# Additive attention with all biases on VectorE and three tanh buffers, blocked du with transposes, and a depthwise convolution on 64x64 tiles

**Trace summary.** The page is one execution under the profiler, slowest core; times in us unless marked ns, Lnnn a source line. Parts: engine busy times, 40 slices in busy tenths (PEclk is TensorE's granted clock), DMA queues, the critical chain, the costliest instruction groups (busy, mean ns, idle before and its releaser), DMA issues. The chain is left out here.

```text
span 18025.1 us, 718816 instructions
## 1 busy us (share of the span) xinstructions
PE 15012.2 (83%) x323012; PEld 8219.5 (46%) x323012; DVE 13619.0 (76%) x14016; ACT 13995.2 (78%) x23911; POOL 10867.5 (60%) x5044
## 2 busy tenths in 40 slices
PE   8888998777898898777888899877798889877777
PEld 4554554333554555333455455433355455533333
DVE  8997998445998899643899799844599889964333
ACT  5775997996775889799577689799677588979933
POOL 7995998002997899300799599800299789930000
PEclk9999999888999999988999999988899999998887
DMA  1221222000221222000122122200022122200033
GB/s 52 62 62 48 75 76 64 1 1 25 62 62 49 68 72 77 25 1 3 54 60 62 49 74 77 63 1 1 25 61 62 50 67 73 78 25 1 5 118 126
DMA packets 489934, 909.32 MB, mean 50 GB/s; under 512 B 87060, under 2 KB 93862, under 8 KB 483256
## 3 DMA queue, kind: packets, MB, share of 16 engines
q1 hardware_dynamic: 486840, 863.21, 16.1%
HBM read 656.30 MB, written 38.80 MB: 39 GB/s over the span
## 5 line engine op out<-in xcount | busy, mean ns | idle before, releaser
L716 POOL TENSOR_TENSOR arena<-xT,arena 128x1024 f32<-128x1024 f32 x4096 | 9608.0, 2400 | 278.1 <-DVE xT L613 215.1
L613 DVE TENSOR_TENSOR_SCAN xT<-arena,ps 128x512 f32<-128x512 f32 x7168 | 8595.1, 1262 | 342.9 <-issue 230.1
L537 ACT ACTIVATE arena<-arena,na 128x512 f32<-128x512 f32 x8192 | 5707.1, 716 | 1953.9 <-DVE xT L613 1920.8
L392 PEld LDWEIGHTS ps<-arena 64*64 64x64 f32 x262144 | 4352.3, 138 | 3909.0 <-DVE xT L613 2441.2
L392 PE MATMUL ps<-arena 64*64 64x64 f32 x262144 | 4916.2, 225 | 1059.3 <-DVE xT L613 979.3
L414 PE MATMUL ps<-arena,pair 128*64 128x512 f32 x16384 | 4291.0, 624 | 17.4 <-POOL arena L716 17.4
L1281 POOL TENSOR_SCALAR_AFFINE_SELECT arena<-arena 128x128 f32<-128x128 f32 x128 | 49.3, 385 | 4345.3 <-ACT arena L1204 4345.3
L1176 PE MATMUL ps<-arena,w2pick 128*32 128x512 f32 (+3 forms) x13824 | 1811.0, 667 | 932.9 <-ACT arena L1204 785.1
L1219 ACT ACTIVATE arena<-VY,arena 128x2048 f32<-128x2048 f32 (+41 forms) x1536 | 2073.3, 1423 | 110.6 <-PE ps L1176 108.3
L1260 DVE COPY arena<-ps 128x512 f32<-128x512 f32 (+2 forms) x576 | 356.1, 644 | 1836.4 <-PE ps L1152 1836.4
L1176 PEld LDWEIGHTS ps<-arena,w2pick 128*32 128x32 f32 x13824 | 438.8, 125 | 2188.1 <-issue 929.5
(11 more groups left out here) (228 smaller groups left out, 12198.4 us busy)
## 6 DMA issues: line engine op xcount, KB each, us to landing
arena<-c_rows_dram SPq DMA_DIRECT2D x4096, 128.0 KB, 2.9
arena<-arena SPq DMA_DIRECT2D x640, 256.0 KB
arena<-in_u_dram SPq DMA_DIRECT2D x64, 1024.0 KB, 7.3
residual_dram<-xT SPq DMA_DIRECT2D x10, 2048.0 KB, 6.7
xT<-residual_dram SPq DMA_DIRECT2D x48, 256.0 KB, 5.5
xT<-in_xT_dram SPq DMA_DIRECT2D x4, 2048.0 KB, 8.0
xT<-in_xT_dram SPq DMA_DIRECT2D x32, 256.0 KB, 5.3
xT<-residual_dram SPq DMA_DIRECT2D x4, 2048.0 KB, 7.9
```

What stands on the lines that cost most here:

```text
L392: m = e.matmul(b[HP * x:HP * x + HP, u, at:at + HP], duT[HP * r:HP * r + HP, it % 2, j, g * HP:g * HP + HP], D[HP * r:HP * r + HP, 2 * q + ...
L537: e.activation(decay[:, j % NA, :], turned(d) if st.turn_b else d, ACT.Exp, scale=w["na"][:, st.kw, g, q:q + 1]).then_inc(a_ready, 1)
L613: e.tensor_tensor_scan(H[:, 2 * (i % NHS) + h, :], decay[:, j % NA, :], b_pair(i)[:, h, :], first, ALU.mult, ALU.add).then_inc(scan_done, 1)
L716: e.tensor_tensor(G[:, 2 * (i % NGS):2 * (i % NGS) + 2, :], H[:, 2 * (i % NHS):2 * (i % NHS) + 2, :], c.to_broadcast([P, 2, T]), ALU.mult) ...
```

**Old kernel.**

| what | value |
|---|---|
| median time | 18033.1 us |
| the profiled execution's own time, and its span | 18027.1 us, 18025.1 us |
| busy: PE, DVE, ACT, POOL | 15012.2, 13619.0, 13995.2, 10867.5 us |
| granted clock of TensorE, mean | 0.934 of full speed |
| tanh of groups 0 and 2 (L1219), all images | 1536 instructions, 2073.3 us busy, 110.6 us idle before them |
| tanh of groups 1 and 3 (L1214), all images | 384 instructions, 938.2 + 938.1 us busy, no idle before them |
| bias adds of VectorE (L1245), all images | 1536 instructions, 680.2 + 678.6 us busy |
| attention of the first image, window 3400 to 3800 us | of 400 us: ACT 386.9, PE 293.2, DVE 168.3 us busy |
| matmuls on 64x64 tiles in the scan (L392) | 262144 records of 225 ns mean, 4916.2 us busy |
| a stretch of the second scan, window 1900 to 2100 us | of 200 us: POOL 199.06, DVE 190.65, PE 189.19 us busy |

**Reference program.**

```python
# layers 0 and 1, their front: projection, 3x3 depthwise convolution, silu
xc, z = split(x @ w_in)                       # 256 channels each
xa = silu(depthwise_conv3x3(xc, conv_w) + conv_b)
# layers 0 and 1, the scan: four orders of the 4096 positions, state of 16
h = h * exp(delta * A) + (delta * u) * B      # du = delta * u
y = sum_n(h * C)
# layer 2
t = tanh(f[:, :, None, :] + g[:, None, :, :] + b1)     # 4096 x 4096 x 16 values an image
scores = einsum('bija,a->bij', t, w2) + b2
e = exp(scores) * tril(ones, -1)
w = e / (sum(e) + 1e-10)
out = einsum('bij,bjh->bih', w, x)
```

**Modification.** In the attention, VectorE adds the bias for all four groups, ScalarE takes one tanh of all four slices for each group, three buffers go round over the groups of all passes (`g % 3`), and `attend` and `turn_out` come one group earlier on TensorE. The truncation of the slices at the diagonal and the clearing of a buffer are gone. In the scan, du is written in blocks by two GpSimd instructions (four in layer 1's odd orders), and turned by eight transposes in place of sixteen matmuls. In the front, TensorE convolves five blocks of 1024 positions (four of the first half, one of the second) with four matmuls on 64x64 tiles for each tap; VectorE convolves three blocks; ScalarE takes three silu instructions a TensorE block and, in layer 0, half of the start of one half of Y.

```diff
-        own_bias = four(arena[:, 0:4 * PASS])
-        added = [four(arena[:, 4 * PASS:8 * PASS]), four(VY[:, L:L + 4 * PASS])]
-        tanh = [own_bias, added[0], own_bias, added[1]]
+        tanh = [four(arena[:, 0:4 * PASS]), four(arena[:, 4 * PASS:8 * PASS]), four(VY[:, L:L + 4 * PASS])]
...
             def turn_du(s, st, prepped):
...
-                        for r in range(2):
-                            at = 2 * P * r + HP * j
-                            m = e.matmul(ps[HP * r:HP * r + HP, M0 + j // 2, (j % 2) * 2 * P + h * P:(j % 2) * 2 * P + h * P + P],
-                                         du[:, h, at:at + HP], ident[:, :], start=True, stop=True)
+                        m = e.transpose(ps[:, M0 + j // 2, (j % 2) * 2 * P + h * P:(j % 2) * 2 * P + h * P + P],
+                                        du[:, h, j * P:j * P + P], ident[:, :])
...
+        by_pe = [(0, 0), (0, 1), (1, 3), (0, 2), (0, 3)]
+        by_dve = [0, 1, 2]
...
-            for c in range(NCH):
-                e.wait_ge(pad_done, of(q, 2 * min(c + 1, NCH - 1), 2 * NCH))
-                if c >= 2:
-                    e.wait_ge(silu_done, silu_of(q, 0, c - 2))
+            for n, (h, p) in enumerate(by_pe):
+                e.wait_ge(pad_done, of(q, 2 * min(2 * p + 2, NCH - 1) + h, 2 * NCH))
+                if n >= 2:
+                    e.wait_ge(silu_done, silu_of(q, *by_pe[n - 2]))
+                settled(e)
                 for tap in range(9):
-                    a = ROWS * c + tap // 3
-                    m = e.matmul(ps[:, 6 + c % 2, :], diag[:, tap, :], padv[:, 0, a:a + ROWS, tap % 3:tap % 3 + W],
-                                 start=(tap == 0), stop=(tap == 8))
+                    for r in range(2):
+                        for x in range(2):
+                            c = 2 * p + (x ^ r)
+                            a = ROWS * c + tap // 3
+                            m = e.matmul(ps[HP * x:HP * x + HP, conv_bank(n) + (x ^ r), :], diag[HP * r:HP * r + HP, h, tap, :],
+                                         padv[HP * r:HP * r + HP, h, a:a + ROWS, tap % 3:tap % 3 + W], start=(tap == 0), stop=(tap == 8))
...
+            if ly == 0:
+                e.wait_ge(silu_done, of(q, len(turns) - 1, len(turns)))
+                e.activation(Y[:, 0, L // 2:L], V[:, 0, L // 2:L], ACT.Copy, scale=dall[:, 0:1])
...
                         for c in range(4):
                             m = e.matmul(ps[32 * c:32 * c + 32, x, 0:n], w2pick[:, u, :],
-                                         tanh[u][:, c, x * T:x * T + n], start=(u == 0), stop=(u == 3))
+                                         tanh[(4 * a.index + u) % 3][:, c, x * T:x * T + n], start=(u == 0), stop=(u == 3))
                     m.then_inc(sc_mm, 1)
-                    if prev and u == 1:
+                    if prev and u == 0:
                         attend(prev)
-                    if prev and prev.last and u == 2:
+                    if prev and prev.last and u == 1:
                         turn_out(prev.blk)
...
-                    if u % 2:
-                        e.wait_ge(summed, 8 * a.index + 4 * (u // 2) + 4)
-                        t = tanh[u][:, :, 0:a.N]
-                        i = e.activation(t, t, ACT.Tanh)
-                    else:
-                        since(e, sc_mm, 4 * a.index + u - 1)
-                        for c in range(4):
-                            n, f = a.width(u, c), A16 * a.blk + 4 * c + u
-                            i = e.activation(tanh[u][:, c, 0:n], a_g[:, a.off:a.off + n], ACT.Tanh, bias=f_bias[:, f:f + 1])
+                    e.wait_ge(summed, 16 * a.index + 4 * u + 4)
+                    t = tanh[(4 * a.index + u) % 3][:, :, 0:a.N]
+                    i = e.activation(t, t, ACT.Tanh)
                     i.then_inc(th_done, 1)
...
-                since(e, sc_mm, 4 * (a.index - 1) + u + 1)
+                g = 4 * a.index + u
+                since(e, sc_mm, g - 2)
                 for c in range(4):
...
-                    e.tensor_scalar(tanh[u][:, c, 0:a.N], a_g[:, a.off:a.off + a.N], f_bias[:, f:f + 1], None, ALU.add).then_inc(summed, 1)
+                    e.tensor_scalar(tanh[g % 3][:, c, 0:a.N], a_g[:, a.off:a.off + a.N], f_bias[:, f:f + 1], None, ALU.add).then_inc(summed, 1)
...
                 if nx:
-                    add_bias(nx, 1)
-                    add_bias(nx, 3)
+                    for u in range(4):
+                        add_bias(nx, u)
```

More of the change, by code:

```diff
@@ L127, in program @@
         xn = region("G", 2 * T).rearrange("p (n t) -> p n t", t=T)
-        diag = region("a", 9 * P).rearrange("p (a t) -> p a t", a=9)
+        diag = region("a", 2 * 9 * HP).rearrange("p (h a t) -> p h a t", h=2, a=9)
         acc = region("H", 4 * T).rearrange("p (b t) -> p b t", b=2)
@@ L206, in program @@
         diag_done, cv_done, cvd_done, silu_done = sem("diag_done"), sem("conv_pe"), sem("conv_dve"), sem("silu_done")
-        yi_done = sem("y_started")
         zx, zp, zs = sem("z_norm"), sem("z_proj"), sem("z_silu")
@@ L223, in attn_sem @@
             return s
-        cleared = attn_sem("tanh_buffers_cleared")
         summed = attn_sem("bias_added")
@@ L315, in built_count, with blocks @@
             return sum(1 for x in range(p * NS + n + 1) if by_pool(ly, x // NS, x % NS) == own)
+        def blocks(v):
+            return v.rearrange("p (j r t) -> p j r t", r=2, j=4)
         def b_pair(i):
@@ L362, in turn_du @@
                 e = s.e
-                e.wait_ge(du_done, st.it + 1)
+                e.wait_ge(du_done, 2 * st.it + 2)
                 e.wait_ge(delta_done, prepped)
@@ L679, in inputs @@
                     e.wait_ge(dut_ps, it)
[L680 to L684, removed]
-                else:
[L686 to L689, removed]
-                        if ly == 0 and st.back:
[L691 to L695, removed]
+                for h in range(2):
+                    u = order(ly, st.k % 2, st.nat, h)
+                    d = delta[:, st.p % 2, h, :]
+                    o = blocks(du[:, h, :])
+                    if len(u.shape) == 4:
+                        for r in range(2):
+                            i = e.tensor_tensor(o[:, :, r, :].rearrange("p j (w h) -> p j w h", w=4),
+                                                d[:, 2 * P * r:2 * P * r + 2 * P].rearrange("p (j w h) -> p j w h", j=4, w=4),
+                                                u[:, r].rearrange("p (j w) h -> p j w h", j=4), ALU.mult)
+                    else:
+                        u = u.rearrange("p (r j t) -> p r j t", r=2, j=4) if len(u.shape) == 2 else u.rearrange("p (r j) t -> p r j t", r=2)
+                        o, d = o.rearrange("p j r t -> p r j t"), d.rearrange("p (r j t) -> p r j t", r=2, j=4)
+                        if ly == 0 and st.back:
+                            u = u[:, ::-1, ::-1, ::-1]
+                        i = e.tensor_tensor(o, d, u, ALU.mult)
+                    i.then_inc(du_done, 1)
             def diagonal(s, ly, st, n):
@@ L791, in program, with silu_of, conv_bank @@
         padv = ypad[:, :, :].rearrange("p s (a b) -> p s a b", a=PW)
[L792 to L798, removed]
+        by_pe = [(0, 0), (0, 1), (1, 3), (0, 2), (0, 3)]
+        by_dve = [0, 1, 2]
+        NPE, NDVE = len(by_pe), len(by_dve)
+        turns = [(0, 0), (1, 0), (0, 1), (1, 1), (1, 3), (0, 2), (1, 2), (0, 3)]
+        def silu_of(q, h, p):
+            return of(q, turns.index((h, p)), len(turns))
+        def conv_bank(n):
+            return (6, 0)[n % 2]
         def dve_front(e, ly, q):
@@ L823, in dve_front @@
             e.scalar_tensor_tensor(gn[:, 7:8], gn[:, 2:3], -1.0, gn[:, 6:7], ALU.mult, ALU.mult).then_inc(gn_v, 1)
-            for tap in range(9):
-                i = e.tensor_scalar(diag[:, tap, :], ident[:, :], w["cw"][:, 0, tap:tap + 1], None, ALU.mult)
+            for h in range(2):
+                for tap in range(9):
+                    i = e.tensor_scalar(diag[:, h, tap, :], pair[:, :], w["cw"][:, h, tap:tap + 1], None, ALU.mult)
             i.then_inc(diag_done, 1)
@@ L832, in dve_front @@
                                 ALU.mult, ALU.add).then_inc(xn_done, 1)
-            for p in range(CP):
+            for n, p in enumerate(by_dve):
                 last = min(2 * p + 2, NCH - 1)
                 e.wait_ge(pad_done, of(q, 2 * last + 1, 2 * NCH))
-                if p >= 2:
-                    e.wait_ge(silu_done, silu_of(q, 1, p - 2))
-                dst = acc[:, p % 2, :].rearrange("p (a b) -> p a b", a=16)
+                if n >= 2:
+                    e.wait_ge(silu_done, silu_of(q, 1, by_dve[n - 2]))
+                dst = acc[:, n % 2, :].rearrange("p (a b) -> p a b", a=16)
                 for tap in range(9):
@@ L844, in dve_front @@
                     else:
-                        e.wait_ge(cvd_done, of(q, 9 * p + tap - 1, 9 * CP))
+                        e.wait_ge(cvd_done, of(q, 9 * n + tap - 1, 9 * NDVE))
```

(52 more changed lines are left out.)

**Forecast.** The prediction took a ring of waits through TensorE, VectorE and ScalarE to bound the attention, not ScalarE's work: 18033 + 430 (attention) - 180 (fronts) + 10 (scan), about 18290 us, range 18020 to 18480 us with eight chances in ten.

**After the run.** New time over old: 1.0234, so slower.

The changed kernel takes 18455.65 us (median of three runs, 18451.53 to 18458.32), against 18033.1 us before: a ratio of 1.0234, with a 95% interval from 1.0211 to 1.0258. The profiled execution has a span of 18449.5 us.

The account below looks back on a forecast made before the run.

Parts of the forecast that it names:

- ScalarE's work: Attention: one tanh for four slices cuts its work from 2073.3 to about 1876.3 us, gaining 197 us only if ScalarE stays full.
- The ring: Attention: each pass is a chain of waits, 34.4 us at 2048 keys; 2.2 us more per pass, 192 passes, +430 us.
- The front: Front: five TensorE blocks in place of eight chunks save 24 us, about 22 remaining; eight fronts give -180 us.
- The scan: Scan: more, smaller GpSimd instructions for du and eight TensorE transposes for sixteen matmuls, together +10 us.

**Why the prediction was right in its direction, missed in two sizes and had the scan wrong.**

The forecast was 18290 us, in a range of 18020 to 18480 us; the measured time is 18455.65 us, slower as forecast.

**The main cause.** The slowdown is a ring of waits in the attention: a closed chain of steps, each waiting for the one before, that goes round once for each pass (up to 2048 keys, worked through as groups 0 to 3 of tanh values). VectorE takes its instructions in order; with three tanh buffers for the adds of all four groups its add for group 3 of a pass has to wait until TensorE has read group 0, which waits for the exp of the pass before; only behind that add come the copies of the turned scores, behind these attend (TensorE's use of those scores), group 1, and the add for the next pass's group 0, whose tanh stands before the next exp. In the mean of 184 passes these steps fill 26.1 of the 26.2 us of a pass. With only VectorE's order changed, copies ahead of that add, the kernel took 17844.3 us in place of 18455.65 us. With the add for group 3 cut to 128 of its up to 2048 columns it took 17761.2 us; with the equal cut of the add for group 2, which no ring passes through, 18462.6 us. It is therefore not the doubled work of VectorE; and TensorE's lower clock came with the ring's idle times and went with them, so it is part of the ring's size and not its cause.

**ScalarE's work: right.** Merged tanh instructions were to save 197 us of ScalarE's work if it stayed full; they saved 206 us (3949.6 to 3743.2 us), and it did not stay full: its idle time before the tanh rose from 110.6 to 975.2 us. (One merged tanh of 2048 keys was counted as 6.92 us; in the trace of the kernel before it takes 7.02 us, which makes ScalarE's work 30.1 us a pass and changes nothing in the forecast.)

**The ring: right in kind, too small.** The estimate was 2.2 us more for each of 192 passes, 430 us; the attention grew by 695.6 us, 3.6 us a pass. The term that was mis-sized is attend. From its first copy to its last matmul it had been taken from the kernel before; in the mean of 188 passes it took 3.92 us there and 5.19 us after. That is 1.3 us of the missing 1.4 us a pass. TensorE now idles while VectorE makes the add ahead of the copies (619.1 us in all before these matmuls, against 75.8 us before), and then runs them at 348 in place of 282 ns. Before the change:

```profile
L1160 PE MATMUL ps<-VY,arena 128*128 128x129 f32 x4224 | 573.5, 282 | 75.8 <-DVE arena L1260 75.8
```

The granted clock is what differs. Of the 4224 records of these matmuls, 28 lay wholly in stretches at the lower of the clock's two levels before the change, and 1741 after it; after it they took 429 ns at the lower level and 281 ns at the full one. Where the copies came first, attend took 3.97 us and its matmuls 286 ns, and TensorE's granted clock in a stretch of 400 us was 0.90, where it was 0.82 in the changed kernel and 0.88 before.

**The front: right in kind, somewhat too large.** The forecast was 22 us for each of eight fronts, 180 us. TensorE's convolution fell by 23.1 us in the first front, as 36 matmuls on 64x64 tiles take 38.86 / 5 = 7.8 us where nine full ones took 61.97 / 8 = 7.7 us for half as many positions. The Trainium skill, in TensorEngine Tiling (Array Packing), section Key Properties, states that different tiles can run their matmuls in parallel; these two figures agree, with all four tiles at work. But ScalarE has more to do at the end: three silu instructions of 2.08 us together after the last block in place of one of 0.69 us, and 2.00 us for a part of Y. The fronts became 160.7 us shorter in the changed kernel. With the front alone changed the kernel took 17915.9 us, a gain of 118 us: there the fronts were 151 us shorter, but the scans 30 us longer, for a reason that stays open.

**The scan: wrong.** The forecast put 10 us of loss on du. It brought a gain of 134 us, by the transposes: with matmuls in their place (attention as before) the kernel took 17901.0 us, with transposes 17767.4 us. The failed step is having looked at GpSimd's instructions and counted transposes for matmuls as nearly equal. Turning du took TensorE 1.97 us in each of 256 steps; the transposes take 1.09 us. That is 0.9 us x 256 = 225 us of TensorE's time, of which somewhat over half came back: VectorE's idle time before its scans is 386.6 us with the transposes and 514.6 us with matmuls.

The misses add up: 266 us too little for the attention, 123 us of gain in the scans not seen and 20 us too much for the front leave the forecast some 163 us short.

**What to carry to other kernels.**

Before letting more stages share the same few buffers, follow one instruction of each engine round a whole period: sum every wait that must come before its own successor, and compare that sum with the busiest engine's work, not with anyone's share of busy time. On an in-order engine, put what another engine is waiting for (here the copies) ahead of what is itself still waiting (here the add); here this was worth 611 us with no work removed. A link that begins after an idle time of TensorE should be costed from rows that follow such an idle time.

**What the runs showed of the hardware that was not expected.**

An fp32 transpose through TensorE leaves one record where the same 128x128 matmul with the identity leaves two, and takes about half the time: 1.09 us for eight against 2.05 us.

The mask of GpSimd, one instruction of 128x128, took 0.29 us when VectorE was quiet and up to 1.48 us while VectorE added. The groups of instructions of the changed kernel:

```profile
L1283 POOL TENSOR_SCALAR_AFFINE_SELECT arena<-arena 128x128 f32<-128x128 f32 x128 | 121.9, 952 | 5327.9 <-ACT arena L1213 5327.9
```

and of that with the add for group 2, the one that runs beside the mask, cut to 128 columns:

```profile
L1283 POOL TENSOR_SCALAR_AFFINE_SELECT arena<-arena 128x128 f32<-128x128 f32 x128 | 38.4, 300 | 5412.8 <-ACT arena L1213 5412.8
```

The Trainium skill, in Advanced Engine Details and Errata, section Mode Summary, states that VectorE's second SBUF port is shared with GpSimd, so that GpSimd's instructions and those of VectorE that use both ports block each other; 952 against 300 ns in the mean agrees with that, though no run here shows that these adds use both ports. It cost nothing here: the two kernels took 18455.65 and 18462.6 us.
